# Two buffers for the factor sums, an earlier load of the down weights, reordered block openings and ends, and B_up's remainders on GpSimd

## The edit

The high parts, remainders and raw values of the sums get a second buffer, in space that another tile has left. The down weights of chunk fc+1 are loaded before its stores; the first stores and the first two sums move into step 0. At block openings unit S4 comes ahead of the transposes, two of the adapter products ahead of unit A22, and both masks ahead of both remainders of the ranks. The last block's masked down sums have a tile of their own. The remainders of `bu` (B_gate and B_up of the adapters) move from VectorE to GpSimd.

```diff
-        sums_hi = sb("gu_sum_hi", [P, len(SUMS), 2 * P], F32R, at=gu_at + 4 * 4 * D)
-        sums_lo = sb("gu_sum_lo", [P, len(SUMS), 2 * P], F32R, at=gu_at + half_gu + 4 * 4 * D)
-        gu_sum = sb("gu_sum", [P, len(SUMS), 2 * P], F32, at=gu_at + half_gu + 4 * 4 * D)
+        sums_at = ((gu_at + 4 * 4 * D, gu_at + half_gu + 4 * 4 * D), (k_at, k_at + 4 * 2 * D))
+        sums_hi = [sb(f"gu_sum_hi{k}", [P, len(SUMS), 2 * P], F32R, at=at[0]) for k, at in enumerate(sums_at)]
...
+            if t == NTB - 1:
+                return td_hi[:], td_lo[:]
             return act_hi[:, q, :], act_lo[:, q, :]
...
+        def plain_ready(n):
+
+            return n + 1 if isinstance(n, int) and n < 2 else 2 * n + 1
+
+        def sums_split(n):
+
+            return n + 3 if isinstance(n, int) and n < 2 else 2 * n + 2
+
+        def stored_factors(eng, n, m, par):
+
+            eng.wait_ge(S[f"factors_out{par}"], STORED * (m + 1))
...
             load_gu(1)
-            store_factors(0, 0, 0)
+            load_dn(0, 0)
 
             def plain_step(fc, n, m, par):
-                load_dn(fc, n)
+                if fc == 0:
+                    store_factors(0, 0, 0)
                 if not last(fc) and not last(fc, 1):
                     raw_free(n + 1)
                     load_gu(fc + 2)
                 if not last(fc):
+                    load_dn(fc + 1, n + 1)
                     store_factors(fc + 1, n + 1, 1 - par)
...
+                if 0 < n < NF * NTB - 1:
+                    own = 1 - n % 2
+                    ahead = min(n + 2, NF * NTB - 1)
+                    for k, count in (("ab_in", NGT), ("ad_in", 1)):
+                        pool.wait_ge(S[f"{k}{ahead % 2}"], 16 * count * (ahead // 2 + 1))
+                    pool.wait_ge(S["bu_hi_s"], n + 2)
+                    low(bu[HALF:P, own], ab[own][HALF:P, :, P:STAB], bu[HALF:P, own], S["bu_lo_s"])
+                    pool.wait_ge(S["bu_lo_s"], n + 2)
...
             def close(t, taken):
                 if t < NTB - 1:
+                    if t == 0:
+                        act.wait_ge(S["factors_out1"], STORED * (NF // 2))
...
-                    high_t(t + 1, (0, 1))
+                    high_t(t + 1, (0,))
                 act.wait_ge(S["td_m"], t + 1)
-                act.wait_ge(S["dn_ps"], NF * (t + 1))
+                if t < NTB - 1:
+                    act.wait_ge(S["dn_ps"], NF * (t + 1))
                 high(td(t)[0], tm[:, 1, :], S["td_hi_s"])
                 high(td(t)[1][0:HALF], tm[0:HALF, 1, :], S["td_hi_s"])
                 if t < NTB - 1:
-                    high_t(t + 1, (2,))
-                    high_tg(t + 1, 0)
-                    high_t(t + 1, (3,))
+                    high_t(t + 1, (1, 2))
...
-            def add_weights(n):
+            def add_weights(n, par, m=()):
...
-                dve.wait_ge(S["factors_out"], STORED * n)
-                dve.wait_ge(S["gu_lo_s"], 2 * n)
+                if m:
+                    stored_factors(dve, n, m[0] - 1, par)
...
                 masked(tm[:, 1, :], psT[:], slice(0, P), t, S["td_m"])
-                if t < NTB - 1:
-                    mask_tg(t + 1, 0)
-                    low_tg(t + 1, 0)
                 dve.wait_ge(S["td_m"], t + 1)
                 dve.wait_ge(S["td_hi_s"], 2 * t + 2)
                 low(td(t)[1][HALF:P], tm[0:HALF, 1, :], td(t)[0][0:HALF], S["td_lo_s"])
                 if t < NTB - 1:
                     dve.wait_ge(S["td_lo_s"], t + 1)
+                    mask_tg(t + 1, 0)
                     mask_tg(t + 1, 1)
+                    low_tg(t + 1, 0)
                     low_tg(t + 1, 1)
...
-                    if not first and not (last(fc) and t == NTB - 1):
-                        low_bu(1 - par, n + 1)
...
                         unit(U_S2, par)
+                        pe.wait_ge(S["snap_s"], 4 * q + 2)
+                        unit(U_S4, par)
                         pe.wait_ge(S["td_m"], t)
                         turn_down(n, m, par, psT)
                         pe.wait_ge(S["tg_m"], 4 * (t + 1))
...
                     lora(0, 1, psU)
+                    if first:
+                        adapted(t - 1, (0, 1))
                     started(3)
...
                     if first:
-                        adapted(t - 1, (0, 1))
+                        adapted(t - 1, (2,))
                         lora_last()
                         turn_next()
-                        adapted(t - 1, (2, 3))
+                        adapted(t - 1, (3,))
```

More of the change, by code:

```diff
@@ L373, in two_layers @@
         plain = [sb(f"gu_plain{k}", [P, 2, 2 * D], F32R, at=gu_at + k * half_gu) for k in range(2)]
-        sums_hi = sb("gu_sum_hi", [P, len(SUMS), 2 * P], F32R, at=gu_at + 4 * 4 * D)
-        sums_lo = sb("gu_sum_lo", [P, len(SUMS), 2 * P], F32R, at=gu_at + half_gu + 4 * 4 * D)
-        gu_sum = sb("gu_sum", [P, len(SUMS), 2 * P], F32, at=gu_at + half_gu + 4 * 4 * D)
+        sums_at = ((gu_at + 4 * 4 * D, gu_at + half_gu + 4 * 4 * D), (k_at, k_at + 4 * 2 * D))
+        sums_hi = [sb(f"gu_sum_hi{k}", [P, len(SUMS), 2 * P], F32R, at=at[0]) for k, at in enumerate(sums_at)]
+        sums_lo = [sb(f"gu_sum_lo{k}", [P, len(SUMS), 2 * P], F32R, at=at[1]) for k, at in enumerate(sums_at)]
+        gu_sum = [sb(f"gu_sum{k}", [P, len(SUMS), 2 * P], F32, at=at[1]) for k, at in enumerate(sums_at)]
         htb_hi, htb_lo = pair("htb", [P, C, TB], at=gu_at)
@@ L397, in two_layers @@
         snap = sb("snap", [P, SNAPS, GT], F32)
+        td_hi, td_lo = pair("td", [P, TB], at=td_at)
         r64_hi, r64_lo = pair("r64", [P, TB], at=td_at)
@@ L443, in two_layers @@
             xa_m xa_hi xa_lo lin_ps out_ps out_v out_st
-            fixb_in gu_add factors_out factors_in0 factors_in1 gate_ps up_ps u_ps l_ps snap_s fin_s xt_sum xt_hi_s xt_lo_s""".split()
+            fixb_in gu_add factors_out0 factors_out1 factors_in0 factors_in1 gate_ps up_ps u_ps l_ps snap_s fin_s xt_sum xt_hi_s xt_lo_s""".split()
         S = {n: sem(n) for n in names}
@@ L611, in raw_free @@
                 sp.wait_ge(S["gu_add"], len(SUMS) * (n + 1))
-                sp.wait_ge(S["gu_lo_s"], 2 * n + 1)
+                sp.wait_ge(S["gu_lo_s"], plain_ready(n))
             def load_gu(fc):
@@ L621, in store_factors @@
             def store_factors(fc, n, par):
-                sp.wait_ge(S["gu_lo_s"], 2 * (n + 1))
+                sp.wait_ge(S["gu_lo_s"], sums_split(n))
                 hi_lo = plain[par][:].bitcast(F32).rearrange("p k (u n) -> p k u n", n=2 * P)
[L625 to L628, removed]
+                done = S[f"factors_out{par}"]
+                sp.dma_start(place(fc)[:, :, 0:2], hi_lo[:, :, 0:2]).then_inc(done, 16)
+                sp.dma_start(place(fc)[:, :, 2:3], hi_lo[:, :, 3:4]).then_inc(done, 16)
+                sp.dma_start(place(fc)[:, 0, 3:], sums_hi[par][:].bitcast(F32)).then_inc(done, 16)
+                sp.dma_start(place(fc)[:, 1, 3:], sums_lo[par][:].bitcast(F32)).then_inc(done, 16)
             def load_factors(fc, par):
@@ L659, in plain_step @@
                     sp.wait_ge(S["up_ps"], NF - 1)
-                    sp.wait_ge(S["factors_out"], STORED * NF)
+                    for k in range(2):
+                        sp.wait_ge(S[f"factors_out{k}"], STORED * len(range(k, NF, 2)))
                     load_factors(0, 1 - par)
@@ L874, in high_h0, with high_plain, high_sums @@
                     high(HT0[t % 2][0][:, c, :], H0_BANK[c][:], S["h0t_hi"])
-            def high_plain(n, par):
+            def high_plain(n, par, m=()):
                 act.wait_ge(S["gu_in"], 16 * (n + 1))
                 act.wait_ge(S["up_ps"], max(n - 1, 0) if isinstance(n, int) else n - 1)
-                act.wait_ge(S["factors_out"], STORED * (max(n - 1, 0) if isinstance(n, int) else n - 1))
+                if m:
+                    stored_factors(act, n, m[0] - 1, par)
                 high(plain[par][:, 0, :], gu_raw[:], S["gu_hi_s"])
-            def high_sums(n):
+            def high_sums(n, par):
                 act.wait_ge(S["gu_add"], len(SUMS) * (n + 1))
-                high(sums_hi[:].rearrange("p u n -> p (u n)"), gu_sum[:].rearrange("p u n -> p (u n)"), S["gu_hi_s"])
+                high(sums_hi[par][:].rearrange("p u n -> p (u n)"), gu_sum[par][:].rearrange("p u n -> p (u n)"),
+                     S["gu_hi_s"])
             def high_bu(par, m):
@@ L912, in _ @@
                 if t == 3:
+                    high_plain(0, 0)
                     act.wait_ge(S["item1_ready"], 1)
                     taken = block_cols(act, 0)
-                    high_plain(0, 0)
-                    high_sums(0)
                 if t < NTB - 1:
@@ L965, in _ @@
             high_first(1, taken)
-            high_plain(1, 1)
             high_tg(0, 0)
             high_tg(0, 1)
+            high_plain(1, 1)
             high_bu(1, 0)
@@ L1007, in step @@
                     if not first and not last(fc):
-                        high_plain(n + 1, 1 - par)
```

(67 more changed lines are left out.)

## What the kernel has to compute

```python
def _L1_cond_ref(x, W_gate, W_up, W_down, A_gate, B_gate, A_up, B_up, A_down, B_down, lora_indices, layer_idx):
    ...
    def lora_add(base, inp, A, B):
        Ab = A[layer_idx][lora_indices]
        Bb = B[layer_idx][lora_indices]
        t = jnp.einsum('bri,bni->bnr', Ab, inp)
        return base + jnp.einsum('bor,bnr->bno', Bb, t) * SCALE
    gate = lora_add(jnp.einsum('bnh,fh->bnf', x, W_gate), x, A_gate, B_gate)
    up = lora_add(jnp.einsum('bnh,fh->bnf', x, W_up), x, A_up, B_up)
    act = jax.nn.silu(gate) * up
    down = lora_add(jnp.einsum('bnf,hf->bnh', act, W_down), act, A_down, B_down)
    return down
...
    x = x + _L0_ffn_ref(_L0_cond_ref(x, L0_cond_weight, itok_B_3_7), ...)
    x = x + _L1_ffn_ref(_L1_cond_ref(x, L1_cond_W_gate, ..., itok_B_2_6, 0), L1_ffn_W, ...)
```

## The kernel as it stood

| | before |
|---|---|
| median of 3 runs, us | 727.12 (726.42 to 731.21) |
| profiled execution, its own time, us | 728.88 |
| span of the profile, us | 727.1 |
| TensorE matmul busy | 675.7 us (93%) |
| VectorE busy | 446.1 us (61%) |
| ScalarE busy | 329.6 us (45%) |
| GpSimd busy | 203.8 us (28%) |
| chain that ended last | PE 62%, DVE 12%, ACT 7%, DMA 7%, issue 6% |

### Profiler output for the unedited kernel

The page is one execution under the profiler, slowest core; times in us unless marked ns, Lnnn a source line. Parts: engine busy times, 40 slices in busy tenths (PEclk is TensorE's granted clock), DMA queues, the critical chain, the costliest instruction groups (busy, mean ns, idle before and its releaser), DMA issues.

```text
span 727.1 us, 12986 instructions
## 1 busy us (share of the span) xinstructions
PE 675.7 (93%) x3957; PEld 589.6 (81%) x3957; DVE 446.1 (61%) x1079; ACT 329.6 (45%) x758; POOL 203.8 (28%) x190
## 2 busy tenths in 40 slices
PE   4999999996998978799999989999979999989998
PEld 3887888875776866699999878999979999977776
DVE  5587777567465557764446765554775555636555
ACT  3675543345333352644445554445465445434310
POOL 2365200404132315432334244232444333000000
PEclk9999999998999999989999999999999999999999
DMA  8894550244786868668777738777848877400113
GB/s 304 333 364 158 188 204 0 80 146 142 254 301 237 302 220 279 235 222 302 269 278 279 262 128 311 270 265 270 299 176 287 298 274 273 154 1 0 59 59 115
DMA packets 42058, 156.28 MB, mean 215 GB/s; under 512 B 6256, under 2 KB 9648, under 8 KB 36240
## 3 DMA queue, kind: packets, MB, share of 16 engines
q1 hardware_dynamic: 31312, 124.37, 47.5%
q0 software_dynamic: 10320, 30.94, 12.2%
q10 hardware_dynamic: 368, 0.29, 0.2%
HBM read 125.43 MB, written 30.15 MB: 214 GB/s over the span
## 4 chain that ended last, share of the span: by engine, by line
PE 62%; DVE 12%; ACT 7%; DMA 7%; issue 6%; SPq 3%; ACTq 2%; DVEq 1%; POOL 0%
PE psD L1760 8%; PE psD L1761 8%; PE psD L1762 8%; PE psX L1760 3%; PE psG L1760 3%; DMA dn_raw<-in_dn 3%; PE psG L1761 3%; PE psG L1762 3%; PE psX L1762 3%; PE psX L1761 3%; PE psU L1762 2%; PE psU L1761 2%; PE psU L1760 2%; DVE gu_sum_lo L1106 2%; DVE tm L1523 2%
## 5 line engine op out<-in xcount | busy, mean ns | idle before, releaser
L751 POOL DMA_INDIRECT ab<-in_ab,idx_tab x88 | 90.7, 1030 | 272.7 <-PE psX L2028 124.9
L1760 PE MATMUL psD<-act_hi,dn_hi 128*128 128x512 f32 x176 | 71.6, 407 | 0.0
L1761 PE MATMUL psD<-act_lo,dn_hi 128*128 128x512 f32 x176 | 69.2, 393 | 0.0
L1762 PE MATMUL psD<-act_hi,dn_lo 128*128 128x512 f32 x176 | 69.1, 392 | 0.0
L893 ACT ACTIVATE snap<-psG 128x256 f32<-128x256 f32 x99 | 38.3, 387 | 59.7 <-PE psG L1762 58.8
L1760 PE MATMUL psG<-xt_hi,factors 128*128 128x256 f32 x198 | 57.1, 288 | 5.3 <-ACT snap L893 5.3
L1761 PE MATMUL psG<-xt_lo,factors 128*128 128x256 f32 x198 | 56.3, 284 | 0.0
L1762 PE MATMUL psG<-xt_hi,factors 128*128 128x256 f32 x198 | 56.1, 284 | 0.0
L782 ACT ACTIVATE dn_hi<-dn_raw 128x512 fp32r<-128x512 f32 x44 | 28.0, 637 | 46.2 <-DMA dn_raw<-in_dn 46.2
L1760 PE MATMUL psX<-xt_hi,factors 128*128 128x256 f32 x132 | 39.1, 296 | 8.7 <-DVE tm L1523 6.0
L1106 DVE TENSOR_TENSOR act_lo<-act_f,act_hi 128x512 fp32r<-128x512 f32 x44 | 30.7, 698 | 24.9 <-ACT act_hi L782 24.9
(11 more groups left out here) (412 smaller groups left out, 2116.0 us busy)
## 6 DMA issues: line engine op xcount, KB each, us to landing
factors<-factors SPq DMA_DIRECT2D x33, 1792.0 KB, 7.5
dn_raw<-in_dn SPq DMA_DIRECT2D x44, 256.0 KB, 2.7
cond_w_raw<-in_cond_w SPq DMA_DIRECT2D x8, 1024.0 KB, 8.5
gu_raw<-in_gu SPq DMA_DIRECT2D x11, 512.0 KB, 3.5
factors<-gu_plain SPq DMA_DIRECT2D x11, 512.0 KB, 3.0
factors<-gu_sum_hi SPq DMA_DIRECT2D x11, 512.0 KB, 3.7
factors<-gu_sum_lo SPq DMA_DIRECT2D x11, 512.0 KB, 4.5
x_all<-in_x_t SPq DMA_DIRECT2D x4, 1024.0 KB, 6.9
```

The lines of the kernel that those rows point to most:

```text
L751: pool.indirect_dma_start(ab[par][:, g, :], None, a["ab"], bass.IndirectOffsetOnAxis(idx_tab[:, NGT * t + g, fc:fc + 1], 0)).then_inc(S[f" ...
L1760: pe.matmul(ps, wh, xh, start=start, stop=False, skip_group_check=True)
L1761: pe.matmul(ps, wh, xl, start=False, stop=False, skip_group_check=True)
L1762: return pe.matmul(ps, wl, xh, start=False, stop=stop, skip_group_check=True)
```

## Measured

Change in run time: +4.4%.

| | before | after |
|---|---|---|
| median, us | 727.25 (726.42 to 731.21) | 759.2 (755.91 to 764.93) |
| ratio after / before | | 1.0436 (95% interval 1.0361 to 1.0512) |
| profiled execution, its own time, us | 728.88 | 764.93 |
| span of the profile, us | 727.1 | 763.1 |
| mean granted clock of TensorE | 0.979 | 0.966 |

What follows compares the result with a forecast made beforehand. The prediction took TensorE's idle waits as the limit in the first block and at block ends, with TensorE itself full in later blocks. Gains 11 + 3 + 6 + 1 = 21 us, kept as 20, gave 707 us, range 696 to 718.

Steps and rivals of the forecast that it cites:

- 14 us gained in block 0: MLP of the first token block: 11 us from TensorE's waits for the SiLU and 3 us from the clock.
- 7 us at the block ends: Three block ends: 6 us from TensorE's waits for masked sums and copies of units, 1 us from the clock.
- the step that called the move free: Later blocks: TensorE is busy 78.20 of 78.20 us, so moving B_up's remainders off VectorE gains nothing there by itself.
- The way to the slower side: GpSimd waits for gathered rows and delivers remainders late: 1 us in each of 33 chunks, near 740 us; slower 0.03.
- the wait for the SiLU: First block's MLP: TensorE waits 16.7 us in eight waits for the SiLU freeing the gate bank; 11 us to go.
- the clock: First block: low-clock spells shrink with the idle time, 1.7 us in the stretch shown, 3 us counted for the block.
- ScalarE's wait for the down weights: First block: ScalarE stands 46.2 us before copies of the down weights, whose load is queued behind four stores of factors.
- the opening stays serial: First block: some of the 16.7 us wait stays, since transfers still have to fit and its opening remains serial.
- the wait of 2.1 us: Very end of the block ends: TensorE waits 2.1 us for the masked down sums; the last block gets its own buffer.
- the waits for the copies of units: Three block ends: TensorE waits 5.3 us for copies of units, among the waits from which 6 us were taken.

## Review

### Why the prediction was wrong

The prediction was 707 us, from 14 us gained in block 0, 7 us at the block ends, and nothing lost by moving the remainders of the adapters' B rows to GpSimd. (A remainder is the low part of a float32 operand that is split for three matmuls. Each block of 512 tokens runs in 11 chunks, and in each of them GpSimd also gathers adapter rows for the chunk two ahead.) The kernel took 759.2 us against 727.25.

**The main cause is the step that called the move free.** The prediction said that the move gains nothing in blocks where TensorE is full, and its sum has no term for what the move costs. With the remainders put back on VectorE and all else of the change kept, the kernel took 713.9 us; so the move costs 45.3 us, more than the whole slowdown of 32 us. The move alone made the kernel before 3.3% slower (95% interval 2.1 to 4.6%). TensorE didn't need the remainder at once: in the stretch read before, it was ready about 4 us ahead of its product. On GpSimd it started 5.5 us after its high part instead of 0.1, took 1.26 us, and kept TensorE waiting for 1.75 us there.

**What failed in it: GpSimd's cycle was not added up.** The engine was busy for 28% of the span, and no sum showed what the move would add to each chunk. GpSimd's timeline runs in program order, and the change makes it wait, in each chunk, for the rows that it has just asked for before it subtracts. Its cycle is then three issues (3.5 us), a landing (5.1 and 5.8 us after the last issue), a subtraction (1.3 us) and 0.9 us to the next issue: 10.7 and 11.4 us in the stretch read, where a chunk takes 9.35 us. With one of the three gathers left out (and 2.75 MB less moved), the cycle in block 1 fell to the 9.35 us of a chunk, the waits of TensorE for the remainders in the middle of blocks 1 and 2 vanished, and the kernel took 736.4 us.

**Part of that cycle was not to be read from the trace before.** There the gathers landed 4.2 and 3.0 us after their issue (medians of the list of transfers), about 2 us after the last issue ended. The same sum with this landing is about 7.6 us, an estimate that would have fitted into 9.35. With the wait for the rows alone the medians were 6.0 and 5.5 us. In one chunk of the kernel before the first gather goes out 3.1 us after the load of the factors (355.01 and 351.91 us); in the stretch of the changed kernel that load goes out at 381.98 us, among the gathers, the last of which is issued at 381.47 us. Whether this is why they land later, no run shows.

**Where the 45.3 us went.** With the wait for the rows alone on GpSimd and nothing else, 725.5 us: 11.6 us more than with nothing there. TensorE waits 9.4 us for the A rows of the next block, which the same engine gathers late. With a subtraction behind it whose result TensorE doesn't need, 733.8 us: 8.3 us more, and those waits are 13.7 us. With the result needed by TensorE, 759.2 us: 25.4 us more. Here TensorE waits 25.3 us for the remainders and only 5.2 us for the A rows, the mean granted clock falls from 0.977 to 0.966, and the same 3957 matmuls are busy for 687.2 us instead of 674.9.

**The way to the slower side was named, and its chance and price were wrong.** The prediction wrote that GpSimd might deliver late while it waits for gathered rows, and put 1 us into each of 33 chunks, near 740 us, at a chance of 3% for anything over 1% slower. The mechanism was the right one. The waits were fewer and longer (13 of up to 4.0 us), and a long one can bring a stretch at a lower clock: 0.83 over the 10 us after a stop of 1.75 us. The late A rows were not foreseen.

**Block 0: the right waits, oversized.** 14 us were expected, 11 of them from the wait for the SiLU and 3 from the clock. With the remainders on VectorE block 0 fell from 134.3 to 129.9 us, 4.4 us. Windows over the block, before and in that run (length, busy us of PE, PEld, DVE, ACT, POOL, granted clock, DMA share, GB/s):

```profile
166.30:300.60 134.30, 115.98 (x553) 95.28 (x552) 84.46 (x172) 55.84 (x99) 42.82 (x38) 0.95 0.73 261
166.40:296.30 129.90, 112.26 (x553) 93.25 (x551) 85.22 (x173) 57.72 (x100) 44.87 (x38) 0.95 0.78 281
```

The same 553 matmuls are busy for 3.7 us less, about what was counted for the clock. The time in which TensorE computes nothing fell only from 18.3 to 17.6 us, where 11 us were to go. ScalarE's wait for the down weights went, and the wait for the SiLU fell from 16.7 to 8.1 us. But the prediction said that the opening stays serial, and it became worse: the third chunk's weights now load behind the first stores, and TensorE stops for 7.7 us, which takes back most of the 8.6 us.

**Block ends: right, and somewhat more than expected.** 7 us were expected. With the remainders on VectorE blocks 1 to 3 are 2.3, 2.5 and 1.7 us shorter and the part behind them 3.1 us, 9.6 us together. The last block's own buffer removed the wait of 2.1 us whole; the waits for the copies of units hardly moved. The gains of the three parts, 4.4 + 6.5 + 3.1, are the 14 us by which that run's span is shorter than before (713.2 and 727.1). So without the move the change gives 14 us where 20 were forecast.

### What to carry to other kernels

Before work is moved to an engine that looks idle, add up its cycle in program order, with the waits that the move itself brings (here issue, landing, subtraction), and compare it with the period of the loop: busy share says nothing of it. A duration that nobody waited for may be longer once the order changes, so leave room for it or measure it with the wait put in alone. An engine that falls behind delivers everything behind it in its order late too, here the gathers of the A rows. When a change bundles several steps, price the one whose failure hits the full engine first: here steps worth 14 us together stood beside one that cost 45.

### What the runs showed of the hardware beyond that

The same gathers landed later in the changed order. The rows of a chunk landed about 2 us after the last issue in the kernel before, by the medians; with the wait alone on GpSimd they landed 5.3 to 6.4 us after the end of the last issue in the rows from 364 to 392 us, beside the load of the factors (1792 KB, a median of 7.9 us in that run).

GpSimd's subtraction disturbed VectorE little here. With the spare subtraction VectorE's own 44 subtractions of `bu` have a mean of 770 ns instead of 689; in block 3 the line reads:

```profile
L1144 DVE TENSOR_TENSOR bu<-ab,bu x10: 687/690/1323, 556.2 to 638.9; 64x512 fp32r<-64x512 f32 x10
```

The columns are the shortest, median and longest in ns: at least one of ten is nearly doubled, and the block is no longer for it (110.2 us against 110.9). The Trainium skill, "SBUF — State Buffer", section "SBUF: two separate sides", says that VectorE operations with two SBUF inputs and GpSimd operations that read SBUF exclude each other for a whole instruction. The trace agrees in so far as the longest is prolonged by 0.63 us, less than the 1.29 us (median) of a GpSimd subtraction in that block; which engine held the other isn't seen in it.
